# A state-space scan with attention beside it: direction borders joined, row buffers doubled, jobs started two steps earlier

## The chip, the cores and the metric

One core of one Trainium2 chip runs the whole program. The time is device microseconds from the start of the program to its end, lower is better; several executions are timed and the median counts. One further execution is profiled.

## The reference, cut to what matters

The input is eight images of 96 x 48 x 48 in float32. Two residual branches follow each other on every image:

```
x = x + L0(groupnorm(x))      # in_proj, depthwise conv, GELU, 4-direction selective scan, layernorm, gate, out_proj
x = x + L1(groupnorm(x))      # qkv, depthwise conv, 8-head attention over 2304 tokens, out_proj

# the scan of L0, for each of 4 directions k, 192 channels d, 16 states n, 2304 steps t:
delta = softplus(dt_w[k] @ dts + dt_b[k])
h[d,n] = h[d,n] * exp(delta[d] * A[k,d,n]) + delta[d] * u[d] * B[n]
y[d]   = sum_n h[d,n] * C[n]
# directions 0 and 1 read the image by rows and by columns, 2 and 3 the same reversed; the four y are added
```

## The kernel before

The program is written by hand in five instruction streams (SyncE = SP, GpSimd = POOL, ScalarE = ACT, VectorE = DVE, TensorE = PE) with semaphores between them. Within a stream everything runs in the order written.

The loop over eight images (`batches`) runs in each pass the scan of image b (`directions`) together with the attention of image b - 1, and then `back`, which does the layer norm, gate, qkv and the front part (projection and convolution) of image b + 2. The first image has no attention beside it, and after the last image its attention runs alone (`attention`).

A scan is 4 directions (kk), each of 72 steps, cut in 3 stretches (q) of 24 steps (t, BODY = 24). A direction is 24 channel tiles of 8 channels x 16 states = 128 partitions; each tile takes three steps (SPT = 3) of 768 columns. A step is: SP loads the delta rows, copied 16 times, five steps ahead (`load_delta`, L492); ACT takes their Exp (L1238); PE copies the three bf16 parts of delta * u to 128 partitions in PSUM (`broadcast_u`, L1803 and L1804); DVE multiplies by the B rows (`mult_b`, L1457) and scans (`scan_chunk`, L1478); POOL multiplies the states by the C rows (L1016); PE sums over the states (`sum_tile`, L1816), one third of a tile later; and every third step DVE takes a finished tile out of PSUM (`y_evacuate`, L1488 and L1490). The B and C rows of a direction lie in `rep`, three 768-column thirds each (`load_rep`, L511; `rep_third` names the slot: four slots for three thirds, so two of a direction's thirds overwrite slots of the direction before).

The two PSUM halves of `u_slot` and the two buffers `h_ring` bind the engines to within two steps of each other: PE's broadcast of step t waits for the scan of step t - 2.

In every step PE also does three attention score matmuls (`score`, L1896) into a ring of two PSUM banks (`ring_slots`, SCAN_RING = 2), ACT takes their Exp (L1251), and PE multiplies four of them at a time with the values (`values`, L1828). `step_scores` gives the score numbers of a step; in the first stretch after `back` they come six steps late, four a step. At steps 1 to 16 of a stretch the attention stretch before is finished (`leftover`: COPY_O 1, denominators 3 and 4, DIVIDE 5, projection 8, residual 16).

A stretch also prepares a third of the next direction's delta and delta * u in three jobs (JOBS = 3). A job is: a load of 12 + 128 rows (`load_job`, L562 and L563, or L567 and L568), a projection on PE (`job`, L1845 or L1849, which takes a bank of the same ring), four ACT passes (L1092 to L1100), six POOL passes (`job_split`), a store of delta (`store_delta`) and four stores of parts (`store_job`). LOAD_JOB = (0, 5, 11) are the steps at which SP issues the loads, JOB_START = (4, 9, 15) those at which PE projects; ACT_STAGES and POOL_STAGES count from there. Job 1 uses the second half of the buffers, jobs 0 and 2 the first half.

At the end of a direction the order written out is: PE does the last six sum groups (`directions`, after the stretches), DVE takes out the last two tiles, and only then the next direction's first step comes; SP waits for the last broadcast, loads `st` (L480) and then thirds 1 and 2 of the next rows, each when POOL has finished the third that it overwrites, and after directions 1 and 3 issues the y stores (`store_y`, L519). When an image's scan is entered (`enter`), SP stores the q and k parts and loads the rows among these stores, the B rows after `a_s3`, the C rows after `v_tr`.

In `start` the first direction's nine jobs are prepared one after another: load, delta store, part stores, and then the next load.

## Time and profile before

| | |
|---|---|
| median of 3 executions | 10107.55 us (10105.56 to 10118.18) |
| span of the profiled execution | 10102.8 us |
| busy share of the span: PE, DVE, ACT, POOL | 78%, 72%, 64%, 60% |
| DMA | 1534.77 MB, 152 GB/s over the span |
| granted TensorE clock, mean | 0.828 |

The profiled span begins with some 307 us of start-up, then eight scans of some 900 us with some 280 us of `back` between them, and ends with some 630 us of the last image's attention. Times in the views are in us from the span's start. A line in square brackets behind an instruction is the idle time of its engine before it, and what ended that.

### The profile page before, as it was taken

The page shows a single profiled execution, that of the slowest core. Times are in us where ns is not written, and L with a number is a line of the kernel's source. Part 1 is how long each engine was busy: PE and PEld are TensorE (multiplying, and loading weights), DVE is VectorE, ACT ScalarE, POOL GpSimd, SP SyncE. Part 2 cuts the span into 40 slices and gives each one's busy share as a digit, 9 for nine tenths or more (in the row PEclk, how much of TensorE's full clock was granted, in tenths as well). Part 3 has the DMA queues.
Part 4 walks back from the last instruction along what each step waited for, and adds up shares of the span by engine and source line. Part 5 has one row for each costly group of instructions (what it writes and reads, how often), then busy time and mean ns, then how long its engine had stood idle before and what let it go on. Part 6 is the DMA issues. An engine that isn't in the chain of part 4 may idle for free.

```text
span 10102.8 us, 176447 instructions
## 1 busy us (share of the span) xinstructions
PE 7866.5 (78%) x54736; PEld 2569.1 (25%) x54736; DVE 7322.5 (72%) x6576; ACT 6466.3 (64%) x11830; POOL 6076.6 (60%) x4450
## 2 busy tenths in 40 slices
PE   5576668888788887888778887888878884888768
PEld 2122222222222232222322222222222221222212
DVE  1788848886688866888488875888668895889620
ACT  2343348775577746777477764877468783777578
POOL 0677627774477735777267763877448783777310
PEclk7565579897898978998788987988789995989789
DMA  2556525654356625565256552565345652565300
GB/s 62 165 182 196 182 72 185 190 187 126 123 187 186 186 86 165 186 187 175 74 185 191 186 162 87 187 192 181 113 137 187 193 184 79 187 189 181 109 27 20
DMA packets 767149, 1534.77 MB, mean 152 GB/s; under 512 B 85304, under 2 KB 411428, under 8 KB 757232
## 3 DMA queue, kind: packets, MB, share of 16 engines
q1 hardware_dynamic: 761584, 1520.71, 48.2%
q8 instruction: 471, 7.72, 0.3%
q14 instruction: 486, 3.98, 0.1%
q10 hardware_dynamic: 4608, 2.36, 0.1%
HBM read 1270.29 MB, written 252.44 MB: 151 GB/s over the span
## 4 chain that ended last, share of the span: by engine, by line
PE 37%; issue 19%; DVE 14%; ACT 11%; DMA 9%; POOL 5%; SPq 4%; ACTq 1%; DVEq 0%; POOLq 0%
PE ps L1896 7%; DMA job_u<-u_scratch 6%; PE ps L1828 6%; PE ps L1762 5%; PE ps L1816 5%; ACT probs_buf L1251 4%; DVE rings L1478 4%; DVE ps L1457 3%; DVE job_buf L1478 3%; POOL hc_buf L1016 2%; PE ps L1803 2%; PE ps L1845 1%; PE ps L2012 1%; ACT rings L1238 1%; PE ps L2011 1%
## 5 line engine op out<-in xcount | busy, mean ns | idle before, releaser
L1251 ACT ACTIVATE probs_buf<-ps 128x384 f32<-128x384 f32 x6912 | 3151.0, 491 | 1168.1 <-PE ps L1896 1102.9
L1016 POOL TENSOR_TENSOR hc_buf<-rings,rep 128x768 f32<-128x768 f32 x1152 | 2094.0, 1818 | 1220.6 <-DVE rings L1478 794.6
L1896 PE MATMUL ps<-qp_buf,kp_buf 108*128 108x384 bf16 x6912 | 2282.3, 351 | 616.4 <-ACT probs_buf L1251 283.2
L1016 POOL TENSOR_TENSOR hc_buf<-job_buf,rep 128x768 f32<-128x768 f32 x1152 | 2094.8, 1818 | 979.1 <-DVE job_buf L1478 970.1
L1457 DVE TENSOR_TENSOR ps<-ps,rep 128x768 f32<-128x768 f32 x2304 | 2175.9, 944 | 506.6 <-PE ps L1804 383.3
L1828 PE MATMUL ps<-probs_buf,v_buf 128*13 128x384 f32 x13824 | 1571.1, 529 | 75.0 <-DVE att_buf L1496 43.9
L1816 PE MATMUL ps<-hc_buf,sum_states 128*32 128x144 f32 x24576 | 1496.8, 331 | 145.0 <-POOL hc_buf L1016 111.3
L1803 PE MATMUL ps<-st_buf,pick_channel 96*128 96x512 bf16 x2304 | 1005.5, 436 | 588.4 <-DVE rings L1478 231.0
L1478 DVE TENSOR_TENSOR_SCAN job_buf<-rings,ps 128x768 f32<-128x768 f32 x768 | 1368.4, 1782 | 100.5 <-ACT rings L1238 55.2
L1896 PEld LDWEIGHTS ps<-qp_buf,kp_buf 108*128 108x128 bf16 x6912 | 648.5, 97 | 3087.2 <-ACT probs_buf L1251 2132.5
L1238 ACT ACTIVATE st_buf<-st_buf,a_cols 128x768 f32<-128x768 f32 x1152 | 1062.2, 927 | 88.0 <-DMA st_buf<-delta_scratch 87.8
L1238 ACT ACTIVATE rings<-rings,a_cols 128x768 f32<-128x768 f32 x1152 | 1065.9, 927 | 79.8 <-DMA rings<-delta_scratch 79.7
L1816 PEld LDWEIGHTS ps<-hc_buf,sum_states 128*32 128x32 f32 x24576 | 565.7, 118 | 1033.6 <-issue 926.6
L1478 DVE TENSOR_TENSOR_SCAN rings<-st_buf,job_buf,ps 128x768 f32<-128x768 f32 x384 | 696.2, 1813 | 79.8 <-POOL hc_buf L1016 28.5
L1478 DVE TENSOR_TENSOR_SCAN rings<-rings,job_buf,ps 128x768 f32<-128x768 f32 x384 | 696.1, 1813 | 53.4 <-ACT rings L1238 4.0
L1478 DVE TENSOR_TENSOR_SCAN job_buf<-st_buf,rings,ps 128x768 f32<-128x768 f32 x384 | 695.4, 1811 | 43.2 <-POOL hc_buf L1016 2.2
L1804 PE MATMUL ps<-st_buf,pick_channel 96*128 96x256 bf16 x2304 | 701.0, 304 | 0.0
L1478 DVE TENSOR_TENSOR_SCAN rings<-st_buf,ps 128x768 f32<-128x768 f32 x384 | 672.7, 1752 | 34.8 <-ACT st_buf L1238 20.8
L339 POOL TENSOR_TENSOR rep<-rep,job_buf 96x1152 f32<-96x1152 f32 x128 | 333.3, 2623 | 461.4 <-ACT job_buf L323 461.4
L1092 ACT ACTIVATE job_buf<-ps,dt_bias_a 128x384 f32<-128x384 f32 x192 | 111.3, 580 | 554.0 <-PE ps L1845 553.8
L1803 PEld LDWEIGHTS ps<-st_buf,pick_channel 96*128 96x128 bf16 x2304 | 231.9, 101 | 896.3 <-DVE rings L1478 304.2
L1845 PE MATMUL ps<-job_d,dt_proj_a 12*128 12x384 f32 x384 | 212.7, 639 | 243.4 <-DMA job_u<-u_scratch 243.4
(196 smaller groups left out, 7851.1 us busy)
## 6 DMA issues: line engine op xcount, KB each, us to landing
st_buf<-delta_scratch SPq DMA_DIRECT2D x1152, 384.0 KB
rings<-delta_scratch SPq DMA_DIRECT2D x1152, 384.0 KB
part_scratch<-job_buf SPq DMA_DIRECT2D x1152, 72.0 KB, 3.2
st_buf<-part_scratch SPq DMA_DIRECT2D x192, 432.0 KB, 6.9
rep<-xd_scratch SPq DMA_DIRECT2D x192, 384.0 KB
job_u<-u_scratch SPq DMA_DIRECT2D x192, 192.0 KB
delta_scratch<-job_buf SPq DMA_DIRECT2D x192, 192.0 KB, 4.8
qp_buf<-qk_scratch SPq DMA_DIRECT2D x864, 36.0 KB
```

The source lines that it names most:

```text
L339: pool.tensor_tensor(dst, dst, tmp[i % 3], ALU.add).then_inc(s["tap_added"], 1)
L1016: pool.tensor_tensor(hc[tile % 2][:, chunk(kk, v)], h_ring[t % 2], rep_third(1, kk, v), ALU.mult).then_inc(s["hc_ready"], 1)
L1238: act.activation(da_ring[t % RD], da_ring[t % RD], ACT.Exp, scale=a_cols[:, bass.ds(q * (2 * TG) + (k * NG * TG + t // SPT), 1)])\
L1251: act.activation(probs[(m % 2) * HG + h], bank(slots["score", p]), ACT.Exp, scale=SCALE)\
L1457: dve.tensor_tensor(u_slot(t), u_slot(t), rep_third(0, kk, t % SPT), ALU.mult)\
L1478: dve.tensor_tensor_scan(o, d0, d1, init, ALU.mult, ALU.add).then_inc(s["h_ready"], 1)
L1762: ins = pe.matmul(square(bank(2 + i, p)), conv_w[i][:, tap * p:(tap + 1) * p], window(pads[i][:, :], tap, 8), start=(tap == 0), stop=(tap ...
L1803: pe.matmul(u_slot(t, 0, 512), pick(t), src[:, 0:512], start=True, stop=True)
L1804: pe.matmul(u_slot(t, 512, SC), pick(t), src[:, 512:SC], start=True, stop=True).then_inc(s["ubc"], 1)
L1816: ins = pe.matmul(ps[32 * j:32 * j + 32, BANK_Y, 0:YP], sum_states[:, 32 * i:32 * i + 32], hc[T % 2][:, col:col + YP], start=(i == 0), sto ...
L1828: ins = pe.matmul(ps[32 * h:32 * h + 13, BANK_PV, 0:PC], v_cols[:, m * HEADS + hg * HG + h, :], probs[(m % 2) * HG + h], start=(m == 0), s ...
L1896: pe.matmul(bank(slots["score", p]), k_parts[:, h, m * 128:(m + 1) * 128], q_ring[:, (kk * NS + q) % 2, h, :], start=True, stop=True).then ...
```

## The change

- `load_job` of job 0 is issued at step 20 of the stretch before (`load_next_job`), the other two at steps 2 and 9; JOB_START becomes (2, 7, 13), so that every stage of a job moves two steps forward.
- `rep` grows from 8 to 12 thirds: every direction has slots that the direction before doesn't use. The six loads of the next direction's rows stand at steps 4, 7, 10, 13, 16 and 19 of stretch 1, without the waits for POOL. The first direction's rows are loaded in `before_enter`, after `g_ready`, no longer among the part stores of `enter`.
- The last six sum groups and the last two evacuations of a direction are done in the first steps of the next one, as at a border between two stretches; only the fourth direction keeps its own end.
- `load_st(kk, 1)` and the third key load move from the end of a direction to steps 2 and 3 of the next stretch; the y stores of direction 1's last stretch to steps 5 to 8 of the next; `y_stored` becomes three semaphores.
- In `start`, job 1 is loaded with job 0, and job 2 before the part stores of job 0.
- `step_scores` reads SCORES_AT, whose entries are 3 t, as PER_STEP * t was. `dynamic_dma_scratch_size` is set to 1024.

The core of the diff:

```diff
-LOAD_JOB = (0, 5, 11)
-JOB_START = (4, 9, 15)
+SCORES_AT = tuple(3 * t for t in range(25))
+REP_STEPS = (4, 7, 10, 13, 16, 19)
+ST_STEP = 2
+LOAD_JOB = (20, 2, 9)
+JOB_START = (2, 7, 13)
...
-        rep = sb("rep", [128, 2 * (SPT + 1) * SC])
+        rep = sb("rep", [128, 4 * L])
...
-            slot = j * (SPT + 1) + (i - kk) % (SPT + 1)
+            slot = ((kk + 1) % 2 * 2 + j) * SPT + i
...
+            def load_next_job(b, kk, q, more):
+
+                if q + 1 == NS:
+                    if kk + 1 == K and not more:
+                        return
+                    b, kk, q = (b, kk + 1, 0) if kk + 1 < K else (b + 1, 0, 0)
+                else:
+                    q = q + 1
+                if kk + 1 < K:
+                    load_job(b, b * K + kk + 1, KS_ORDER[kk + 1], q, 0)
+                elif more:
+                    load_job(b + 1, (b + 1) * K, KS_ORDER[0], q, 0)
...
+                    if t == LOAD_JOB[0]:
+                        load_next_job(b, kk, q, more)
...
+                    if kk == 2 and q == 0 and 5 <= t < 9:
+                        sp.wait_ge(s["y_ev"], kidx * NT)
+                        store_y(1, NS - 1, 4 * (t - 5), 4 * (t - 4))
...
+                    if same and q == 1 and t in REP_STEPS:
+                        third, j = divmod(REP_STEPS.index(t), 2)
+                        load_rep(b, kk + 1, third, (j,))
+                    if q == 0 and kk and t == ST_STEP:
+                        sp.wait_ge(s["ubc"], kidx * DSTEPS)
+                        load_st(kk, 1)
...
-                elif same:
-                    sp.wait_ge(s["ubc"], (kidx + 1) * DSTEPS)
-                    load_st(kk + 1, 1)
-                    for c in range(1, SPT):
-
-                        sp.wait_ge(s["hc_ready"], (kidx + 1) * DSTEPS - (SPT - c))
-                        load_rep(b, kk + 1, c)
...
                 for q in range(NS):
-                    for j in range(JOBS):
-                        load_job(0, 0, KS_ORDER[0], q, j)
+                    load_job(0, 0, KS_ORDER[0], q, 0)
+                    load_job(0, 0, KS_ORDER[0], q, 1)
+                    store_delta(0, 0, q, 0)
+                    load_job(0, 0, KS_ORDER[0], q, 2)
+                    store_job(0, 0, q, 0)
+                    for j in range(1, JOBS):
                         store_delta(0, 0, q, j)
                         store_job(0, 0, q, j)
...
-                sp.wait_ge(s["a_s3"], (b - 1) * 2 + 1)
-                apart(sp)
-                load_rep(b, 0, 0, (0,))
...
+                sp.wait_ge(s["g_ready"], b * NPC)
                 apart(sp)
                 for i in range(SPT):
-                    load_rep(b, 0, i, (1,))
+                    load_rep(b, 0, i)
...
-                    for T in (2 * TG - 2, 2 * TG - 1):
-                        y_evacuate(kidx, NS - 1, T, kk % 2)
+                    if kk + 1 == K:
+                        for T in (2 * TG - 2, 2 * TG - 1):
+                            y_evacuate(kidx, NS - 1, T, kk % 2)
...
                     elif not first:
                         sum_tile(kidx, q - 1, T + 2 * TG, i)
+                    elif kk:
+                        sum_tile(kidx - 1, NS - 1, T + 2 * TG, i)
...
-                    for n in range(8 * TG - 6, 8 * TG):
-                        sum_tile(b * K + kk, NS - 1, n // 4, n % 4)
+                for n in range(8 * TG - 6, 8 * TG):
+                    sum_tile(b * K + K - 1, NS - 1, n // 4, n % 4)
...
-    nc = bacc.Bacc("TRN2", target_bir_lowering=False, num_devices=1)
+    nc = bacc.Bacc("TRN2", target_bir_lowering=False, num_devices=1, dynamic_dma_scratch_size=1024)
```

## Rows read from the trace of the kernel before

**Rows 1.** Windows: us, busy of PE, PEld, DVE, ACT, POOL, PEclk, DMA share, GB/s.

```profile
4333.20:4417.80 84.60, 64.51 (x512) 19.73 (x512) 65.43 (x56) 59.36 (x114) 56.53 (x43) 0.86 0.59 184
4417.80:4490.60 72.80, 62.68 (x534) 19.33 (x533) 65.43 (x58) 58.57 (x112) 58.91 (x45) 0.93 0.60 188
...
9388.00:9455.00 67.00, 57.76 (x524) 17.49 (x524) 64.72 (x58) 53.15 (x99) 45.69 (x26) 1.00 0.48 156
...
3874.00:4786.00 912.00, 757.50 (x6336) 235.10 (x6336) 787.56 (x683) 694.43 (x1324) 703.93 (x525) 0.90 0.59 185
```

**Rows 2.** Waits of DVE, fourth image's scan, 3873.5 to 4785: total, times, longest.

```profile
DVE ps L1457 <- PE ps L1804: 42.7, 24, 9.3
DVE ps L1457 <- DMA rep<-xd_scratch: 19.8, 7, 6.2
...
DVE rings L1478 <- POOL hc_buf L1016: 4.7, 2, 4.1
```

**Rows 3.** Timeline of DVE, border of directions 1 and 2: start, us, idle before.

```profile
4332.13 0.31 DVE L1488 TENSOR_TENSOR y_acc<-ps,y_acc 128x144 f32<-128x144 f32 x1 [4.03 <-PE ps L1816]
...
4340.99 0.97 DVE L1457 TENSOR_TENSOR ps<-ps,rep 128x768 f32<-128x768 f32 x1 [5.31 <-DMA rep<-xd_scratch]
```

**Rows 4.** Timeline of PE at the same border.

```profile
4329.92 2.15 PE L1816 MATMUL ps<-hc_buf,sum_states 128*32 128x144 f32 x32 [4.11 <-POOL hc_buf L1016]
...
4344.90 1.39 PE L1834 MATMUL ps<-att_buf,pick_den 128*128 128x384 f32 x2
...
4356.83 1.64 PE L1845 MATMUL ps<-job_d,dt_proj_a 12*128 12x384 f32 x2 [8.26 <-DMA job_u<-u_scratch]
```

**Rows 5.** Timeline of DVE, border of two stretches of one direction, and step 5.

```profile
4418.25 0.29 DVE L1490 COPY y_acc<-ps 128x144 f32<-128x144 f32 x1
...
4435.85 0.96 DVE L1457 TENSOR_TENSOR ps<-ps,rep 128x768 f32<-128x768 f32 x1 [4.26 <-PE ps L1804]
```

**Rows 6.** Timeline of DVE where the fourth image's scan is entered.

```profile
3886.28 1.81 DVE L1478 TENSOR_TENSOR_SCAN rings<-st_buf,job_buf,ps 128x768 f32<-128x768 f32 x1 [4.06 <-POOL hc_buf L1016]
...
3904.21 0.31 DVE L1490 COPY y_acc<-ps 128x144 f32<-128x144 f32 x1 [6.47 <-PE ps L1816]
```

**Rows 7.** Waits of DVE, last image's scan, 8573 to 9470.

```profile
DVE ps L1457 <- PE ps L1804: 31.6, 21, 9.1
...
DVE ps L1457 <- DMA rep<-xd_scratch: 16.1, 8, 4.1
```

**Rows 8.** Chain that ended last, third image: start, us, what.

```profile
2766.30 10.69 DMA job_u<-u_scratch
```

**Rows 9.** Timeline of SP's queue behind the border of directions 1 and 2.

```profile
4336.84 12.90 SPq L519 DMA_DIRECT2D y_scratch<-y_acc  x16
...
4351.51 0.37 SPq L563 DMA_DIRECT2D job_u<-u_scratch  x1
```

**Rows 10.** Waits of PE, fourth image's scan, 3873.5 to 4785.

```profile
PE ps L1896 <- ACT job_buf L1094: 23.0, 35, 1.3
```

**Rows 11.** Timeline of SP's queue in start-up, third stretch of jobs.

```profile
232.07 0.35 SPq L562 DMA_DIRECT2D job_d<-xd_scratch  x1
...
256.10 0.32 SPq L567 DMA_DIRECT2D job_d<-xd_scratch  x1
...
269.04 3.98 SPq L511 DMA_DIRECT2D rep<-xd_scratch  x6
```

**Rows 12.** Timeline of DVE in start-up, the same jobs.

```profile
238.71 0.56 DVE L354 TENSOR_TENSOR job_buf<-job_buf 128x384 f32<-128x384 f32 x1 [8.54 <-ACT job_buf L1100]
...
241.53 0.56 DVE L375 TENSOR_TENSOR job_buf<-job_buf 128x384 bf16<-128x384 f32 x1
...
263.81 0.56 DVE L354 TENSOR_TENSOR job_buf<-job_buf 128x384 f32<-128x384 f32 x1 [9.70 <-ACT job_buf L1100]
```

**Rows 13.** DMA queues of the page: packets, MB, share of 16 engines.

```profile
q1 hardware_dynamic: 761584, 1520.71, 48.2%
```

**Rows 14.** Costliest groups of the page: busy, mean ns, idle before and its releaser.

```profile
L1251 ACT ACTIVATE probs_buf<-ps 128x384 f32<-128x384 f32 x6912 | 3151.0, 491 | 1168.1 <-PE ps L1896 1102.9
...
L1092 ACT ACTIVATE job_buf<-ps,dt_bias_a 128x384 f32<-128x384 f32 x192 | 111.3, 580 | 554.0 <-PE ps L1845 553.8
```

More of the change, by code:

```diff
@@ L91, in step_scores @@
         return range(4 * max(t - LATE, 0), 4 * max(t + 1 - LATE, 0))
-    return range(PER_STEP * t, PER_STEP * (t + 1))
+    return range(SCORES_AT[t], SCORES_AT[t + 1])
 def ring_slots(att, prev, prep, scan=True):
@@ L270, in build @@
         ks_loaded = [sem(f"ks_loaded{i}") for i in range(SPT)]
+        y_stored = [sem(f"y_stored{i}") for i in range(NS)]
         def piece(c):
@@ L691, in stretch @@
                 nb, nk = (b, KS_ORDER[kk + 1]) if same else (b + 1, KS_ORDER[0])
-                if same and q == 1:
-                    if kk:
-                        sp.wait_ge(s["hc_ready"], kidx * DSTEPS)
-                    load_rep(b, kk + 1, 0)
+                if same and q == 1 and kk:
+                    sp.wait_ge(s["hc_ready"], kidx * DSTEPS)
+                    apart(sp)
+                if q == 1 and kk == 0 and ab is not None:
+                    sp.wait_ge(s["v_tr"], (ab + 1) * 5)
+                    apart(sp)
                 for t in range(BODY):
@@ L757, in stretch @@
                     load_st(kk, 2 * q + 3)
-                elif same:
-                    sp.wait_ge(s["ubc"], (kidx + 1) * DSTEPS)
-                    load_st(kk + 1, 1)
-                    for c in range(1, SPT):
-                        sp.wait_ge(s["hc_ready"], (kidx + 1) * DSTEPS - (SPT - c))
-                        load_rep(b, kk + 1, c)
-                elif more:
+                elif not same and more:
                     store_job(kidx + 1, 0, NS - 1, 2)
-                if turn:
-                    next_keys(ab, i, 2)
             def store_part(b, o, r):
@@ L858, in directions @@
                     stretches(sp, lambda q, first: stretch(b, kk, q, ab, more))
[L859 to L861 removed]
+                sp.wait_ge(s["y_ev"], (b + 1) * K * NT)
+                store_y(K - 1, NS - 1, 0, 8)
             def store_out(ab):
@@ L882, in back @@
                     front_step(fb, 0, 19)
-                sp.wait_ge(s["y_stored"], (b + 1) * (2 * NS * 256))
-                apart(sp)
+                for q in range(NS):
+                    sp.wait_ge(y_stored[q], (b + 1) * 512)
+                    apart(sp)
                 sp.dma_start(y[0], y_dram[0, 0:DA, :]).then_inc(s["y_loaded"], 16)
@@ L1011, in stretch @@
                                 pool.wait_ge(rep_loaded[1][v], 16 * (kidx + 1))
-                            if v == 0 and not (first and tile < 2):
+                            if v == 0 and not (first and kk == 0 and tile < 2):
                                 pool.wait_ge(s["hc_used"], kidx * (NG * TG) + q * (2 * TG) + (tile - 1))
@@ L1464, in scan_chunk @@
                 dve.wait_ge(s["da_ready"], X + 1)
-                if not (first and t < 2):
+                if not (first and kk == 0 and t < 2):
                     dve.wait_ge(s["hc_ready"], X - 1)
-                if not (first and t == 0):
+                if not (first and kk == 0 and t == 0):
                     dve.wait_ge(s["h_ready"], X)
@@ L1799, in broadcast_u @@
                 X = kidx * DSTEPS + q * BODY + t
-                if not (first and t < 2):
+                if not (first and kk == 0 and t < 2):
                     pe.wait_ge(s["h_ready"], X - 1)
```

40 lines of the change are left out of this document (20 added, 20 removed).

## Prediction

> **What bounds the kernel now.** I read the busy shares first: no engine is full. Then the windows by stretch [rows 1]: in the fourth image's scan, 912.0 us, DVE works 787.6, more than any other engine, and the same 65.4 in a stretch of 84.6 us as in one of 72.8; what differs between stretches is how long DVE stands. The last stretch of the last image, which has attention but neither jobs nor a next direction, takes 67.0 us: there PE, ACT and POOL keep up and the step is DVE's multiply and scan alone. So a scan without other waits would take some 12 x (65.6 + 2.3) = 815 us, and 97 us of each are waits. The waits of DVE [rows 2], and the timelines at the places where they stand, say which.
>
> - *Border of two directions* [rows 3, 4]: PE's last four sum groups wait 4.11 us for POOL's last products, and DVE stands 4.03 us before it takes out the last tile; then the first multiplies wait for rows, here 5.31. At a border of two stretches [rows 5] the same evacuation comes without a gap.
> - *Step 5 of a stretch* [rows 2, 4, 5]: PE stands at step 4 in front of job 0's projection until its load has landed (8.26 us here), and DVE's next multiply, whose broadcast is queued behind that projection, is late. Of the 42.7 us in 24 waits for PE, the eleven at step 5 hold 38, the other 13 some 4.
> - *Entering a scan* [rows 6]: POOL waits for the C rows (4.06), then PE for the first keys (6.47).
>
> **The change part by part**, against the profiled execution of 10102.8 us; the median of the runs is 4.75 above it.
>
> *Sums carried over the border.* They are the same instructions, at steps 0, 2 and 3 of the next stretch, where at every other border they already stand; the analog is that border [rows 5], so the gap goes. 8 images x 3 borders x 4.0 = 97 us. The carried evacuations cost their 0.3 us before and after.
>
> *Rows in slots of their own.* The waits for rows are 19.8 us a scan [rows 2]. One of 6.2 is at the entry, where PE's first broadcast comes about as late: I count it as nothing (bounds 0 and 6). The rest is 13.6, of which 12.0 at the borders. With 12 in six images, and as an estimate 10 in the last (16.1 with the entry [rows 7]) and 9 in the first: 91 us. The loads move past no wait of POOL any more, but they stand in SP's queue and in the DMA rings in stretch 1: six issues of some 0.5 us each, three steps apart, and 393 kB each, that is 2.1 us at the 184 to 188 GB/s there [rows 1], ahead of the next delta, which is loaded five steps (14 us) before its use. Hidden, as long as that lead lasts.
>
> *The entry.* The C rows are there: 4.06 + 1.6 of rows, 7 times = 40 us. The keys: their load is issued by SP at step 3, so it moves with the steps, and some 2.4 MB of rows no longer stand ahead of it; of the 6.47 I take half, 7 x 3.2 = 23 us (bounds 0 and 45). The rows now load during `back`, where they delay the odd stores; ACT has some 13 us of slack for these, so 0 (bound: +3 us, 7 times).
>
> *Job 0 loaded at step 20 and used at step 2.* SP issues it after the scan of step 19; PE needs it after that of step 0: five steps, 14 us, against some 11 before, and in front of the border's `st` load instead of behind it. The load's landing took 10.7 us in the chain [rows 8], and behind direction 1 it wasn't even issued until 16 y stores had taken 12.9 us [rows 9]; job 2, loaded four steps ahead in the middle of a stretch, leaves no wait of this kind at its own step. So I take the step-5 waits as gone: 38 x 6 = 228 us; in the last image, which has three stretches fewer with jobs, 27 of its 31.6 [rows 7]; in the first, whose waits are mixed with those on the front's convolutions, 19 (bounds 0 and 30). Together 274. The Trainium skill ("DMA: Bandwidth & Descriptors", Anatomy of one DMA) fits a DMA alone as 2.0 us + bytes / 436 GB/s, stated for the path by GpSimd; for these 197 kB that is an estimate of 2.4 us. By it a load four steps ahead is never late for its own sake, so moving it would bring nothing and the time would be 9850. The row, 10.7 us, differs, and the row decides: the load waits in line.
>
> *The same jobs two steps earlier.* All four ACT passes and six POOL passes now stand at steps 2 to 10 (job 0), beside denominators (3, 4) and DIVIDE (5), past which job 0 has moved. POOL has two operations of 1.0 us more at step 5, against slack of a step; nothing. ACT and PE share the two-bank ring: a score of PE that waits for a job's Relu stood 35 times for 23.0 us, 0.66 each, and most of that is hidden [rows 10]. With the waits gone there is less time to catch up, so I put back 0.5 us in each of 84 stretches: 42 us (bounds 0 and 0.66 x 3 x 84 = 166).
>
> *Start-up.* A stretch's three jobs take 269.0 - 232.1 = 37.0 us [rows 11]. After: job 0's first operation on DVE comes 6.6 us after its load is issued, and its six operations take 3.4 [rows 12], up to 242.1; job 1, already loaded, follows at once, up to 245.5; job 2's load is issued when the second of job 0's operations is done, at 239.9, and needs 7.7 us more, as there (256.1 to 263.8) [rows 11, 12], so it is done at 251.0, and with the stores the next stretch starts at 252.9. That is 20.8 us instead of 37.0, three times: 48 us.
>
> *The rest.* The moved `st` and key loads and the y stores are issued at steps 2 to 8, four stores of 0.4 to 0.8 us a step, at most a step's length of 2.8 us; the deltas behind them have five steps. The y stores' new semaphores are waited for at step 6, a stretch later: nothing. SCORES_AT gives the same numbers as before: nothing. No row shows the scratch, and the loads run in a hardware queue [rows 13]: nothing.
>
> Sum: 97 + 91 + 40 + 23 + 274 + 48 - 42 = 531 us. 10102.8 - 531 + 4.75 = 9577, say **9575 us**, 5.3% less. A scan would take some 845 us, 30 above the 815 that DVE alone needs.
>
> **The rivals.**
>
> 1. *Job 0 still lands late.* For it: in front of a new direction's stretch the `st` load, and in stretch 1 the row loads, are in the same line, and SP must first pass the waits of step 19 (for part stores issued a step before). Against it: job 2's example. Half of the step-5 waits stay, at step 3: 9575 + 137 = 9712. If all of them stay, because something else than the load's place in line makes PE late there, 9575 + 274 = 9850.
> 2. *The moved row loads hold up the deltas.* The Trainium skill (same page, Queues, rings and completion order) has each DMA engine take the descriptors of a ring in order, so a load moved forward delays all that is issued behind it; the late load behind the y stores agrees with it [rows 9]. The bytes stay the same, in less time, some 197 GB/s instead of 185. If each of the six loads costs its 2.1 us at ACT: 6 x 2.1 x 24 = 302, so 9877. Against it: the lead of 14 us, and a DMA share of 0.59 [rows 1].
> 3. *More comes off.* The clock granted was 0.86 in the stretch with the longest waits and 1.00 in the last [rows 1], so part of it stood at 1.2 GHz instead of 2.4; with the gaps gone PE is earlier everywhere, nothing needs to be put back and the key wait goes whole: 9575 - 42 - 23 = 9510, with the entry's wait for rows 9470.
> 4. *Slower than before: the ring locks at steps 2 to 4.* If job 0, the denominators and six scores of steps 2 and 3 went strictly one after another through two banks, each passing from PE to ACT and back, DVE would stand for PE's 1.64 + 1.39 [rows 4] and ACT's four job passes of some 0.55, two of 0.5 and six Exps of 0.49 [rows 14], together 9.2 us, in each of 84 stretches: 773 instead of the 42 put back, so 9575 + 731 = 10306. It decides from 6.8 us a stretch on (573 / 84). Against it: the same job beside the denominators' Exp at step 4 costs under 1 us now [rows 10].
> 5. *It doesn't do what it says*: SP comes to step 20 so late that the load is issued where it was, and the sums wait for POOL all the same. Then about 10100. The border of two stretches speaks against it [rows 5].
>
> **How the numbers follow.** Forecast (9530 to 9640) 0.60; more comes off (9450 to 9530) 0.13; job 0 still late (9640 to 9800) 0.16; all of job 0's waits stay, rows hold up deltas, or the ring costs 3 to 6 us a stretch (9800 to 10085) 0.06; no change 0.02; slower 0.03. The range 9490 to 9700 holds the forecast, most of the second and about half of the third. A measurement of this kernel tells 0.2%, 20 us, from no change: faster 0.95, same 0.02, slower 0.03.
>
> **What would show it.** Right: at a direction's border the evacuation of the last tile stands without idle time, no wait for rows in the scan, step 5 without a wait for PE, the scan's window near 845 us with DVE's busy time unchanged near 788, and the first multiply of the first scan near 259 instead of 307. Wrong step by step: waits for PE at steps 3 and 4 (rival 1), ACT's Exp of the deltas waiting for DMA in stretch 1 (rival 2), PE's scores waiting for ACT's Relu for much more than 23 us a scan (rival 4). The forecast is wrong as a whole if the waits of DVE only change their places and the scan stays over 890 us.

## The result, and the profile after

The changed kernel takes 10018.7 us (median of 4 runs, 9999.4 to 10035.3) beside 10106.6 us of the kernel before (10090.4 to 10118.2): a ratio of 0.9906, 95% interval 0.9883 to 0.9928. It is faster by 0.9%, not by the 5.3% forecast, and the time lies 319 us above the upper end of the range. The profiled execution spans 10002.2 us, 100.6 us less than before.

Where the span went, taken from the start of the first multiply and the end of the last scan step of each image, in the profiled execution of each kernel:

| part of the span, us | before | after | difference | forecast |
|---|---|---|---|---|
| up to the first multiply | 307.2 | 256.0 | -51.2 | -48 |
| eight scans | 7267.4 | 7152.4 | -115.0 | -483 |
| seven stages between scans | 1895.1 | 1958.3 | +63.2 | 0 |
| from the last scan on | 633.2 | 635.5 | +2.3 | 0 |

The forecast for the scans is the sum 97 + 91 + 40 + 23 + 274 less the 42 put back, 483. Two things are to be explained: the 368 us that the scans didn't give, and the 63 us by which the stages between them grew.

First the windows of the changed kernel (us, busy of PE, PEld, DVE, ACT, POOL, granted clock, DMA share, GB/s): two neighbouring stretches of the fourth image, a last stretch without jobs, the fourth image's scan.

```profile
4081.90:4155.00 73.10, 63.17 (x532) 19.42 (x531) 65.60 (x58) 58.49 (x111) 58.93 (x44) 0.93 0.61 207
4155.00:4228.00 73.00, 63.85 (x486) 18.93 (x485) 61.67 (x55) 55.66 (x105) 54.92 (x42) 0.84 0.60 186
9299.60:9366.70 67.10, 57.95 (x512) 17.34 (x511) 65.12 (x59) 51.65 (x96) 45.65 (x26) 0.95 0.40 130
...
3775.90:4687.00 911.10, 784.88 (x6338) 236.43 (x6336) 789.23 (x681) 699.38 (x1326) 702.68 (x525) 0.88 0.59 183
```

Beside [rows 1]: the scan is as long as it was (911.1 for 912.0), DVE's work is the same (789.2 for 787.6), and a stretch without jobs is as short as it was (67.1 for 67.0). But TensorE is busy for 784.9 us where it was for 757.5, with the same number of matmuls (6338 for 6336), at a granted clock of 0.88 for 0.90: the same work takes 27 us more, since more of it runs at the lower of the clock's two levels.

What was to go did go. The waits of DVE in that scan, after (total, times, longest), and its timeline at a direction's border and at the first multiply:

```profile
DVE ps L1479 <- PE ps L1832: 53.1, 39, 5.3
DVE y_acc L1512 <- PE ps L1844: 17.1, 13, 4.9
DVE job_buf L1500 <- ACT rings L1260: 10.4, 20, 0.8
DVE y_acc L1510 <- PE ps L1844: 10.2, 10, 2.2
DVE rings L1500 <- ACT rings L1260: 9.5, 11, 0.9
```

```profile
4004.74 0.94 DVE L1479 TENSOR_TENSOR ps<-ps,rep 128x768 f32<-128x768 f32 x1
4005.59 0.30 DVE L1512 COPY y_acc<-ps 128x144 f32<-128x144 f32 x1
4006.16 1.75 DVE L1500 TENSOR_TENSOR_SCAN rings<-st_buf,ps 128x768 f32<-128x768 f32 x1 [0.28 <-issue]
...
255.98 0.97 DVE L1479 TENSOR_TENSOR ps<-ps,rep 128x768 f32<-128x768 f32 x1 [34.86 <-PE ps L1832]
```

No wait for rows is left (19.8 us in [rows 2]), the border's evacuation at 4005.59 stands without a gap (4.03 in [rows 3]), and the first multiply starts at 256.0 (forecast: near 259). In place of the 42.7 us in 24 waits of [rows 2] stand 53.1 in 39, shorter and more of them. Where, says a sum over the timeline: DVE's idle time at each step, mean over the stretches 2 to 12 of the images 2 to 7 (66 stretches; the first of an image, which has the entry, is left out).

| us a stretch | step 1 | step 3 | 4 | 5 | 8 | 9 | 14+15 | 23 | all steps |
|---|---|---|---|---|---|---|---|---|---|
| before | 0.81 | 0.13 | 0.14 | 3.43 | 0.13 | 0.48 | 0.19 | 1.21 | 9.45 |
| after | 0.00 | 2.02 | 0.85 | 0.15 | 1.35 | 1.57 | 0.85 | 0.13 | 8.84 |

Steps 1 (rows), 5 (job 0) and 23 (border) are empty, and steps 3, 4, 8, 9, 14 and 15 have taken their place: the steps right behind each job's new place at 2, 7 and 13.

What happens there. TensorE's timeline at the start of the stretch at 4155 (start, length, what, idle before), and under it DVE's:

```profile
4155.77 0.62 PE L1924 MATMUL ps<-qp_buf,kp_buf 108*128 108x384 bf16 x2
4157.96 0.34 PE L1924 MATMUL ps<-qp_buf,kp_buf 108*128 108x384 bf16 x1 [1.57 <-ACT probs_buf L1273]
4158.15 0.39 PE L1831 MATMUL ps<-st_buf,pick_channel 96*128 96x512 bf16 x1
...
4158.97 1.01 PE L1873 MATMUL ps<-job_d,dt_proj_a 12*128 12x384 f32 x2
4159.91 0.50 PE L1924 MATMUL ps<-qp_buf,kp_buf 108*128 108x384 bf16 x1
4160.34 0.71 PE L1844 MATMUL ps<-hc_buf,sum_states 128*32 128x144 f32 x8
4161.48 0.50 PE L1924 MATMUL ps<-qp_buf,kp_buf 108*128 108x384 bf16 x1 [0.43 <-ACT job_buf L1116]
4161.91 1.48 PE L1856 MATMUL ps<-probs_buf,v_buf 128*13 128x384 f32 x8
...
4163.62 0.63 PE L1831 MATMUL ps<-st_buf,pick_channel 96*128 96x512 bf16 x1
...
4165.03 1.61 PE L1862 MATMUL ps<-att_buf,pick_den 128*128 128x384 f32 x2
```

```profile
4164.50 0.97 DVE L1479 TENSOR_TENSOR ps<-ps,rep 128x768 f32<-128x768 f32 x1 [0.57 <-PE ps L1832]
4167.25 0.31 DVE L1510 TENSOR_TENSOR y_acc<-ps,y_acc 128x144 f32<-128x144 f32 x1 [1.79 <-PE ps L1844]
...
4170.94 1.81 DVE L1500 TENSOR_TENSOR_SCAN rings<-rings,job_buf,ps 128x768 f32<-128x768 f32 x1 [0.87 <-ACT rings L1260]
```

At step 1 TensorE has neither partial sums nor values; with two scores out it stands 1.57 us until ScalarE has emptied a bank of the ring. A moment later its matmuls run at 1.2 GHz: a score lasts 0.50 us for 0.34, eight sums 0.71 for 0.45, eight values 1.48 for 0.84. And now come job 0 (1.01), both sums, values, and at step 3 the denominators (1.61). The broadcast of step 3 starts 5.5 us after that of step 2, where a step has 2.8. The sums of step 3 are late, DVE stands 1.79, and ScalarE's Exp for the next scan is late by 0.87.

The wait of 1.57 us is longer than usual, since here ScalarE itself had stood for a delta's load:

```profile
4156.59 0.94 ACT L1260 ACTIVATE st_buf<-st_buf,a_cols 128x768 f32<-128x768 f32 x1 [0.60 <-DMA st_buf<-delta_scratch]
```

In most of the 66 stretches the wait at step 1 is 0.87 us, and over 1.2 in only 11% of them. The kernel before has it too, 0.86 us at the same step. What is new is the work that follows it at once. Over the same 66 stretches the broadcast of step 3 (the second of its two matmuls, 0.42 us for 0.27) ran at the lower level in 77%, that of step 6 in 55%, that of step 8 in 48%; before it was 55% at step 3, where DVE stood 0.13 us, 94% at step 5, right behind the wait for job 0's load, and none at step 8. The clock is hardly low more often than before, in some three broadcasts a stretch both times; it is low at fuller steps. DVE's idle time goes with it: at step 8 of the changed kernel it is 2.20 us in the 32 stretches whose broadcast is at the lower level and 0.55 in the other 34; at step 3 it is 2.18 in 51 and 1.49 in 15, so that there something else counts as well. That the fall of the clock comes with such waits the rows show; that it costs time had to be tried.

In the stage behind a scan, ScalarE's copies of the odd chunks (idle time before them, by what ended it), and SP's queue ahead of them:

```profile
L1234 ACT COPY y_acc<-ps x42: 479/479/480, 141.7 to 7347.9; 128x384 f32<-128x384 f32 x42
its engine sat idle before it (us, times) until:
  PE ps L1761: 90.7, 35
  DMA xd_scratch<-y_acc: 66.6, 6
```

```profile
2513.67 6.11 SPq L516 DMA_DIRECT2D rep<-xd_scratch  x6
...
2524.62 18.47 SPq L654 DMA_DIRECT2D xd_scratch<-y_acc  x4
```

Before, the copies waited for TensorE alone (83.4 us, 40 times) and the four stores took 13.95 us in the queue at the same place. Now six copies, one in each of six images, wait 66.6 us for a store: each is the fourth of its image and needs the buffer that the first one's store still reads. That is about the 63 us.

### The profile page after: what moved, and what is told of

It reads as the page before. It is cut to its first block, busy times and chain, and to the rows that moved or that the text cites. A ratio compares the mean times of both kernels' runs of the same rounds, so it can differ in the third digit from the quotient of the medians.

```text
span 10002.2 us, 176695 instructions
## 1 busy us (share of the span) xinstructions
PE 8044.3 (80%) x54736; PEld 2582.7 (26%) x54736; DVE 7343.9 (73%) x6576; ACT 6487.4 (65%) x11830; POOL 6064.1 (61%) x4450
## 4 chain that ended last, share of the span: by engine, by line
PE 40%; issue 21%; DVE 17%; ACT 11%; DMA 4%; POOL 4%; SPq 2%; ACTq 1%; DVEq 0%; POOLq 0%
PE ps L1924 8%; PE ps L1856 7%; PE ps L1844 6%; DVE rings L1500 5%; PE ps L1790 5%; DVE ps L1479 4%; ACT probs_buf L1273 4%; DVE job_buf L1500 4%; PE ps L1831 2%; PE ps L2042 1%; POOL hc_buf L1038 1%; PE ps L2041 1%; ACT rings L1260 1%; PE ps L1873 1%; ACT job_buf L1116 1%
## 5 line engine op out<-in xcount | busy, mean ns | idle before, releaser
L1844 PE MATMUL ps<-hc_buf,sum_states 128*32 128x144 f32 x24576 | 1543.0, 336 | 44.3 <-DVE y_acc L1510 33.7
L1009 POOL TENSOR_TENSOR att_buf<-att_buf 128x384 f32<-128x384 f32 x96 | 95.9, 999 | 446.4 <-ACT att_buf L1287 446.4
L1649 DVE TENSOR_SCALAR y_acc<-ps 96x1152 f32<-96x1152 f32 x32 | 43.3, 1354 | 432.1 <-PE ps L2086 432.0
```

Source lines behind the costliest of these rows:

```text
L1844: ins = pe.matmul(ps[32 * j:32 * j + 32, BANK_Y, 0:YP], sum_states[:, 32 * i:32 * i + 32], hc[T % 2][:, col:col + YP], start=(i == 0), sto ...
```

## The experiments

Three questions: whether the scans' 368 us are the jobs' new place, whether job 0's load was ever worth 274 us, and whether the clock is a cause. A time is compared with the changed kernel by the ratios to the kernel before, which ran on the same chip each time. The last two columns are from the profiled execution of each kernel: the eight scans, and VectorE's idle time in the same 66 stretches.

| kernel | us | ratio to before, 95% | eight scans | idle a stretch |
|---|---|---|---|---|
| changed kernel | 10018.7 | 0.9906 (0.9883 to 0.9928) | 7152.4 | 8.84 |
| jobs at 4, 9, 15 again | 9797.3 | 0.9689 (0.9666 to 0.9713) | 6960.8 | 6.62 |
| rows behind the odd stores | 9983.4 | 0.9869 (0.9848 to 0.9890) | 7191.3 | 8.89 |
| leftover two steps later | 9931.9 | 0.9820 (0.9804 to 0.9836) | 7066.3 | 7.70 |
| scores in another rhythm | 9869.0 | 0.9756 (0.9736 to 0.9775) | 7028.5 | 7.16 |
| before, with the early load alone | 9975.7 | 0.9875 (0.9856 to 0.9895) | 7133.5 | 7.81 |
| four more broadcasts at step 1 | 9948.9 | 0.9851 (0.9834 to 0.9867) | 7075.1 | 7.84 |
| four more broadcasts at step 19 | 10001.0 | 0.9890 (0.9866 to 0.9915) | 7135.7 | 8.61 |
| job 0 at step 1 | 9769.2 | 0.9675 (0.9659 to 0.9691) | 6925.9 | 6.06 |
| all five groups in steps without sums | 9789.0 | 0.9688 (0.9672 to 0.9704) | 6944.7 | 6.10 |
| job 0 at 1, rows split | 9763.7 | 0.9658 (0.9642 to 0.9674) | 6944.2 | 6.06 |
| the same and scores in another rhythm | 9716.4 | 0.9612 (0.9596 to 0.9628) | 6896.5 | 5.53 |
| the same, rhythm changed at steps 1 to 8 only | 9811.5 | 0.9699 (0.9676 to 0.9722) | 6996.3 | 6.76 |

**The jobs back in their places, all else as changed.**

```diff
-LOAD_JOB = (20, 2, 9)
-JOB_START = (2, 7, 13)
+LOAD_JOB = (22, 5, 11)
+JOB_START = (4, 9, 15)
```

> The changed kernel with one part undone: the jobs start again at steps 4, 9 and 15 of a stretch instead of 2, 7 and 13, and their loads are issued at steps 22 (of the stretch before), 5 and 11. Job 0's load is still early. Theory 1 (place): the 5.5 to 6 us of new idle time in each of some 84 stretches come from jobs that now stand one step ahead of the denominators (step 3) and the projection (step 8), where they stood one step behind; a scan falls from some 905 us to some 850 us, and the kernel takes 9550 to 9700 us. Theory 2 (no slack): the places don't matter, a stretch pays for its jobs wherever they stand, and the idle time appears at steps 4, 5 and 9 to 10 instead; 9950 to 10060 us. Between the two, the loss would be part place and part something else.

9797 us: 219 us come off (0.9906 - 0.9689 of 10107), about half of what the theory of the place wanted (319 to 469) and far more than no slack allows. Idle time at steps 3, 4, 8 and 9 falls from 2.02, 0.85, 1.35 and 1.57 to 0.14, 0.13, 0.13 and 0.54; TensorE's busy time in the fourth scan from 784.9 to 758.2. Two things hold the rest back. At step 5 stay 1.57 us (before: 3.43), though in the fourth scan no projection of job 0 waits for its load. And a wait comes up that the kernel before doesn't have in its scans and the changed one hardly has, TensorE's broadcast at the border waiting for `st` (waits of PE, whole kernel; the 44.5 and 39.5 are one wait each in start-up):

```profile
PE ps L1831 <- DMA st_buf<-part_scratch: 121.0, 23, 44.5
```

```profile
PE ps L1831 <- DMA st_buf<-part_scratch: 43.7, 6, 39.5
```

The first row is of this kernel, the second of the changed one. That is 76.5 us in the scans for 4.2, so 72.3 us that the shift saves. The likely reason, not tried by itself: with the sums carried over, the next direction starts earlier, and the parts of jobs at steps 9 and 15 come too late for its `st` load. So the jobs' new place costs the scans 7152.4 - 6960.8 + 72.3 = 264 us, and pays back 72.3 of them. (VectorE itself stands 56 us longer at these borders, which makes it 248.)

**The leftover two steps later, jobs where the change puts them.**

```diff
-COPY_O, DEN_MM, DEN_LN, DEN_EXP, DIVIDE, PROJ_MM, PROJ_EV, RESIDUAL = 1, 3, 3, 4, 5, 8, 8, 16
+COPY_O, DEN_MM, DEN_LN, DEN_EXP, DIVIDE, PROJ_MM, PROJ_EV, RESIDUAL = 1, 5, 5, 6, 7, 10, 10, 18
```

> The changed kernel with the jobs left at steps 2, 7 and 13, and the previous stretch's leftover work moved two steps later instead (denominators at 5 for 3, their logarithm and exponential at 5 and 6, the division at 7, the projection at 10 for 8, the residual at 18), so that jobs stand one step behind or ahead of it as they did in the kernel before. Theory 1 (place): what costs is the neighbourhood, not the step's number; the time falls as with the jobs moved back, to 9560 to 9720 us. Theory 2 (no slack, or the steps 2 and 7 themselves): 9950 to 10060 us.

9932 us, 87 less than the changed kernel: just under the second theory's lower end and far from the first. Step 3 falls from 2.02 to 1.15, step 8 from 1.35 to 0.92, while step 15 rises to 1.28 from 0.62. The neighbours are a part; jobs at 2 and 7 are late without them too.

**The scores in another rhythm.**

```diff
-SCORES_AT = tuple(3 * t for t in range(25))
+FEW, MANY = (2, 3, 7, 8, 13, 14), (1, 5, 10, 16, 19, 22)
+SCORES_AT = tuple(3 * t - sum(f < t for f in FEW) + sum(m < t for m in MANY) for t in range(25))
```

> The changed kernel with the scores in another rhythm: two instead of three at the steps where a job's matmuls stand and the step behind each (2, 3, 7, 8, 13, 14), four at steps 1, 5, 10, 16, 19 and 22; 75 in a stretch as before. Theory 1 (TensorE and ScalarE are overfull in those steps): half or more of the 5.5 to 6 us of a stretch go, 9600 to 9800 us. Theory 2 (the chain between the job, ScalarE and TensorE makes the delay, not the amount of work): under 60 us come off, 9950 to 10020 us, or the four-score steps add idle time of their own and it is slower.

9869 us, 152 less than the changed kernel and between the two theories: the load of single steps matters, though a score loads ScalarE as well as TensorE, and the run doesn't tell these two apart. Steps 4, 8 and 9 fall to 0.13, 0.51 and 0.77, while step 14 rises to 0.81 from 0.23; step 3 stays at 2.07, and at 3 the broadcast is at the lower level in 86% of the stretches. What stands ahead of step 3 is not touched by it.

**Job 0's early load alone, on the kernel before.**

```diff
-LOAD_JOB = (0, 5, 11)
+LOAD_JOB = (22, 5, 11)
...
-                    if prep and t in LOAD_JOB:
+                    if prep and t in LOAD_JOB[1:]:
                         load_job(nb, kidx + 1, nk, q, LOAD_JOB.index(t))
+                    if t == LOAD_JOB[0]:
+                        load_next_job(b, kk, q, more)
...
+                    load_job(0, 1, KS_ORDER[1], 0, 0)
```

> The kernel before with one part of the change alone: job 0's operands are loaded at step 22 of the stretch before instead of at step 0; the jobs stay at steps 4, 9 and 15, the row slots and the borders stay as they were. The theory of the prediction: the whole 274 us of step 5's waits come off, 9815 to 9860 us. The rival, that a job costs some 1.5 us of step 5 even with its load in time (six of eleven stretches of the kernel before show 1.3 to 1.7 us there beside five with 2.7 to 9.7 us): 274 less 84 times 1.5, so about 150 us come off, 9930 to 9980 us.

9976 us, 132 off by the medians and 126 by the ratio, near the rival's 150 and half of the 274. TensorE's projection of job 0 waits for its load nowhere in the scans any more; in the kernel before it waited 182.6 us over the eight scans, in 56 stretches. (In the mean over six images it is five stretches that show 1.3 to 1.7 us at step 5, and six that show 2.7 to 9.7; the expectation has the two counts the wrong way round.) The costliest group of DVE's multiplies, the kernel before and this one (busy, mean ns, idle before and what ended it):

```profile
L1457 DVE TENSOR_TENSOR ps<-ps,rep 128x768 f32<-128x768 f32 x2304 | 2175.9, 944 | 506.6 <-PE ps L1804 383.3 <-DMA rep<-xd_scratch 121.2
```

```profile
L1473 DVE TENSOR_TENSOR ps<-ps,rep 128x768 f32<-128x768 f32 x2304 | 2176.5, 945 | 339.4 <-PE ps L1820 225.0 <-DMA rep<-xd_scratch 112.1
```

Step 5 goes from 3.43 to 1.59 us a stretch and no lower. So some 1.5 us of the wait were never the load's: they stay when the job at step 4 has its operands there. And this one part, alone, is faster than the whole change by 0.3% (9976 for 10019; the intervals overlap).

**The rows of the next image behind the odd stores.**

```diff
 def before_enter(b, fb):
-    sp.wait_ge(s["g_ready"], b * NPC)
-    apart(sp)
-    for i in range(SPT):
-        load_rep(b, 0, i)
...
         for i in (4, 5):
             store_odd(fb, i)
+    sp.wait_ge(s["g_ready"], b * NPC)
+    apart(sp)
+    for i in range(SPT):
+        load_rep(b, 0, i)
```

> The changed kernel with the six row loads of the next image's direction 0 queued on SP behind the odd chunks' stores of the stage after the scan, not ahead of them. Theory 1 (queue): the stage after the scan is some 10 us longer in each of six images because the loads of 6.1 us stand ahead of four stores of 18.5 us, so that ScalarE's copy of odd chunk 3 waits 9.6 us instead of 2.7; moved behind, 40 to 60 us come off, 9955 to 9980 us. Theory 2: the stores are late for another reason, or the loads are then late for the first multiply: within 15 us of the changed kernel's time.

9983 us, 37 off. The stages between scans fall from 1958.3 to 1888.6, less than before the change, and no copy waits for a store any more; but scans now begin with a wait for GpSimd's first products, whose C rows are now late (DVE's waits for POOL, whole kernel, the changed one and this one):

```profile
DVE rings L1500 <- POOL hc_buf L1038: 4.4, 4, 3.0
```

```profile
DVE rings L1500 <- POOL hc_buf L1038: 54.1, 9, 10.4
```

So the queue theory holds for the stores, and about half of the gain is taken back where the rows are used (scans of 7191.3 us for 7152.4).

**Four broadcasts more at step 1, and the control at step 19.** The copies compute the same values again into the same place; the control has `t == 19` in the last line.

```diff
-            def broadcast_u(kidx, kk, q, t, first):
+            def broadcast_u(kidx, kk, q, t, first, again=0):
...
-                pe.matmul(u_slot(t, 0, 512), pick(t), src[:, 0:512], start=True, stop=True)
+                for n in range(1 + again):
+                    pe.matmul(u_slot(t, 0, 512), pick(t), src[:, 0:512], start=True, stop=True)
...
-                        broadcast_u(kidx, kk, q, t, first)
+                        broadcast_u(kidx, kk, q, t, first, 4 if prep and prev and t == 1 else 0)
```

> The changed kernel with four more copies of the first half of the broadcast matmul at step 1 of every stretch that has jobs (about 0.9 us of TensorE's time, same result), where TensorE otherwise waits 1.57 us for ScalarE before a score and then runs the job of step 2 and the broadcast of step 3 at 1.2 GHz in 77% of the stretches. If the fall of the clock is a cause of the lost time: the share of slow broadcasts at step 3 falls, TensorE's busy time falls in spite of the added work, and 40 us or more come off, 9880 to 9980 us. If it is only a companion: 10000 to 10060 us, the added work hidden or paid.

> The control of the run with four more broadcasts at step 1: the same four copies (about 0.9 us of TensorE's time) at step 19 of the same stretches, a step without partial sums whose broadcasts are all at 2.4 GHz in the changed kernel. If the gain came from where TensorE stood idle before its clock fell, nothing comes off here: the changed kernel's time within 20 us, or some us more. If any added work on TensorE lifts the clock: 30 to 70 us come off as with step 1.

With more work at step 1 the kernel takes 9949 us, 56 less than the changed kernel by the ratios; with the same work at step 19, where nothing waits, 16 less, which is within what these runs can tell. The intervals of the two (0.9834 to 0.9867 and 0.9866 to 0.9915) just touch. TensorE at step 1 and 2 of a stretch with the added work:

```profile
4063.14 1.25 PE L1832 MATMUL ps<-st_buf,pick_channel 96*128 96x512 bf16 x5
4064.23 0.27 PE L1833 MATMUL ps<-st_buf,pick_channel 96*128 96x256 bf16 x1
4064.34 0.49 PE L1925 MATMUL ps<-qp_buf,kp_buf 108*128 108x384 bf16 x2
4065.25 0.34 PE L1925 MATMUL ps<-qp_buf,kp_buf 108*128 108x384 bf16 x1 [0.42 <-ACT probs_buf L1273]
...
4066.67 0.91 PE L1874 MATMUL ps<-job_d,dt_proj_a 12*128 12x384 f32 x2
4067.51 0.34 PE L1925 MATMUL ps<-qp_buf,kp_buf 108*128 108x384 bf16 x1
4067.78 0.45 PE L1845 MATMUL ps<-hc_buf,sum_states 128*32 128x144 f32 x8
4068.72 0.34 PE L1925 MATMUL ps<-qp_buf,kp_buf 108*128 108x384 bf16 x1 [0.49 <-ACT job_buf L1116]
4068.99 1.48 PE L1857 MATMUL ps<-probs_buf,v_buf 128*13 128x384 f32 x8
```

The wait for ScalarE is 0.42 us, here and in most stretches, instead of the usual 0.87 (the expectation has the 1.57 of the one stretch shown above); the scores and sums of step 2 run at 2.4 GHz, and the clock falls later, at the values of 4068.99. Broadcasts at the lower level at step 3: 52% for 77%; with the control 76%. Step 3's idle time: 1.02 us for 2.02; with the control 1.83. And this one kernel tells its own stretches apart by the clock: at step 3 VectorE stands 1.76 us in the 34 with the broadcast at the lower level, 0.24 in the other 32. So the clock is a cause. Neither kernel tells how much of the 264 us it makes, since the added work costs something too and the steps 6 to 9 keep their falls (45% and 48% at 6 and 8).

**Job 0 at step 1, and all groups in steps without sums.**

```diff
-JOB_START = (2, 7, 13)
+JOB_START = (1, 7, 13)
```

> The changed kernel with job 0 at step 1 instead of 2; jobs 1 and 2 stay at 7 and 13, the denominators at 3, the projection at 8. Step 1 is one of those without partial sums (every third step). Theory 1a (the job must not meet the partial sums and the denominators in two adjoining steps): the 2.9 us at steps 3 and 4 fall to 1 us or less while those at 8 and 9 (3.2 us) stay: 120 to 170 us come off, 9840 to 9900 us. Theory 1b (any two of job, denominators and projection within a few steps cost the same): within 50 us of the changed kernel.

> The changed kernel with all five extra matmul groups of a stretch in the steps that have no partial sums: jobs at 1, 7 and 13, denominators at 4 (for 3), projection at 10 (for 8), what follows them moved as far. Theory 1a (TensorE's load of single steps decides): most of the 5.5 to 6 us of a stretch go, a scan takes 850 us or less, 9580 to 9720 us. Theory 1b (the chain of waits between ScalarE and TensorE in the two-slot ring decides): no better than with the jobs moved back, 9780 us or more.

The first takes 9769 us, 233 off by the ratios, more than the theory of the load by steps gave it. It fills the empty place of step 1 with work that was to be done anyway: step 3 and 4 fall to 0.94 and 0.25, step 8 too (0.23, from 1.35), and the fourth scan's window is

```profile
3709.50:4579.00 869.50, 751.26 (x6338) 230.91 (x6336) 787.93 (x681) 697.62 (x1327) 703.76 (x525) 0.92 0.60 192
```

33.6 us less for TensorE than in the changed kernel. The second, with denominators and projection moved into the steps without sums as well, takes 9789 us and gains nothing over the first: step 3 falls on to 0.46 and step 9 from 1.44 to 0.74, but step 8 rises to 0.74 and step 15 from 0.69 to 1.35. By its number that is theory 1b, yet with job 0 the place did count; for denominators and projection the steps without sums are not what decides, and neither theory tells the three groups apart.

**Together.** Rows split: the loads of the first third stay ahead of the odd stores, four go behind them. Then the rhythm of above fitted to job 0 at step 1: two scores at 1, 2, 7, 8, 13 and 14, four at 4, 5, 10, 16, 19 and 22; then that rhythm at 1, 2, 7 and 8 alone (four at 4, 5, 10 and 16).

```diff
-                for i in range(SPT):
-                    load_rep(b, 0, i)
+                load_rep(b, 0, 0)
...
                     for i in (4, 5):
                         store_odd(fb, i)
+                for i in range(1, SPT):
+                    load_rep(b, 0, i)
```

> Job 0 at step 1 (as in the run with that alone, 9769 us), and of the next image's six row loads only the first third's two stay ahead of the odd chunks' stores, four go behind the last of them. With all six behind, the stage after the scan gained some 60 us in six images but GpSimd's first multiplications by C lost 50.6 us waiting for late rows. If it is the queue on SP: the stores find a shorter queue and the first rows still come in time, so that 35 to 60 us come off, 9710 to 9735 us. If the four late loads are missed at steps 1 to 2 of the scan, or two ahead hold the stores up as six did: 9755 us or more.

> As the run before it in this list, with the scores in another rhythm: two at steps 1, 2, 7, 8, 13 and 14, four at 4, 5, 10, 16, 19 and 22. Theory 1a (TensorE's load of single steps decides): another 40 to 120 us come off the 9.1 us per scan at step 9's and 8 us at step 14 and 15's broadcast, 9600 to 9690 us. Theory 1b (with job 0 at step 1 the rest is the chain of waits between ScalarE and TensorE): within 30 us of the run before it.

> As the run with job 0 at step 1, the row loads split and the scores in another rhythm (9716 us), with the rhythm changed at steps 1, 2, 7 and 8 alone (two scores) and four at 4, 5, 10 and 16; three at 13 and 14. There the broadcast of step 14 was slow in 83% of the stretches and DVE waited 16 us a scan for it, against 6 us where the scores were even. If the two scores at 13 and 14 leave TensorE idle and let its clock fall: those 10 us a scan come back, 9640 to 9690 us. If the four scores at 16, 19 and 22 or the job itself make step 14 late: within 25 us of 9716.

The split brings 17 us by the ratios, less than expected (by its number the second case, 9755 or more), and the intervals overlap. The copies' wait for a store falls to 20.4 us, the stages to 1914.0, and DVE's waits for POOL's products are 29.9 us for 4.4: both halves of the queue pay (waits of ACT and of DVE):

```profile
ACT y_acc L1235 <- DMA xd_scratch<-y_acc: 20.4, 6, 4.5
...
DVE rings L1501 <- POOL hc_buf L1039: 29.9, 8, 7.2
```

The rhythm brings another 47, between its two theories, and with 9716 us and a ratio of 0.9612 this is the fastest kernel of the study. The last one was a miss for both theories: with three scores left at 13 and 14 it takes 9811 us. Its idle time at steps 14 and 15 is 3.07 us (2.25 with the full rhythm, 1.53 with even scores), and step 14's broadcast is at the lower level in 94% of the stretches. The wait goes with the clock: at step 14 VectorE stands 1.86 us in the 62 stretches with the broadcast at the lower level and 0.13 in the other 4; with the full rhythm it is 1.88 in 55 and 0.13 in 11. Why the clock falls there more often is open; what the run shows is that no step of the rhythm could be set by itself.

## Why the prediction was wrong

The gap is 430 us of the profiled spans: 10002.2 for the 10102.8 - 531 = 9571.8 forecast. It closes in three terms.

- **Sums over the border, rows, entry, start-up: right.** VectorE's waits by place, all images together, before and after: the evacuation at the directions' borders 94.5 us and none (forecast: 97 less), rows at these borders 87.2 and none (91 less), rows and C rows at steps 1 and 2 of the entry 38.0 and about 1 (40 less), the keys at step 6 of the entry 49.8 and 29.2 (23 less). Start-up gave 51 for 48. The sum fits too: with the jobs in their old places the scans fall by 306.6 us, and with the waits for `st` that this kernel has more of, 72.3 or 56, that is 363 to 379. The terms give 97 + 91 + 40 + 23 = 251, and the load as measured 134 (scans of 7267.4 and 7133.5 us): 385.
- **"So I take the step-5 waits as gone ... Together 274": the term was mis-sized.** It came to about 134 in the scans: 140 us missing. The prediction put all of the 38 us at step 5 down to the load [rows 2], because PE's projection waits for it in [rows 4]. TensorE's own waits in that scan said less. The kernel before, where the row is job 0's, and after, where the one wait left for a job's load is job 2's, at step 13:

```profile
PE ps L1845 <- DMA job_u<-u_scratch: 24.0, 7, 8.3
```

```profile
PE ps L1877 <- DMA job_u<-u_scratch: 1.1, 1, 1.1
```

  Seven of twelve projections waited, 24.0 us in all, and in the mean over six images five of eleven stretches had only 1.3 to 1.7 us at step 5: the job without a late load. Here the wait at the same step of every stretch had two parts, and the stretches where it was shortest showed the part that stays. The comparison with job 2, "leaves no wait of this kind at its own step", looked at the load, not at what the job itself does to the next step. What was left at step 5, 1.59 us a stretch with the load in time, had been hidden under the wait for the load.
- **"I put back 0.5 us in each of 84 stretches: 42 us": the step that failed.** The jobs two steps earlier cost 264 us in the scans by the run with the jobs back (248 with VectorE's count of the `st` waits); 42 + 228 = 270 is what the account needs, once 140 of the missing 368 are the load's. That is some 3 us a stretch, and 82 to 98 us over the upper bound of 166. The bound was taken from one wait, a score that stands for a job's Relu [rows 10], and that wait hardly grew (25.8 us for 23.0). What grew was the rest of TensorE's step: its busy time, by 27 us a scan at the lower clock, and the scores' waits for ScalarE's Exps (46.2 us for 39.5). The waits of PE in the fourth scan, after:

```profile
PE ps L1924 <- ACT probs_buf L1273: 46.2, 56, 3.0
PE ps L1924 <- ACT job_buf L1116: 25.8, 31, 1.7
PE ps L1831 <- DVE rings L1500: 22.6, 33, 2.3
```

  The bound would have had to come from the whole of TensorE's step, not from one wait between two engines: TensorE has 757.5 us of work in the 815 us that DVE alone needs [rows 1], so 0.2 us of slack a step in the mean, and a job of 1.64 us [rows 4] beside sums and values does not fit in that.
- **"The rows now load during `back` ... 0 (bound: +3 us, 7 times)": wrong, +63.** ScalarE's slack of some 13 us was that of its copies; the store that the fourth copy waits for did not have them. Six copies wait 66.6 us, 11 each; with two loads ahead it is 20.4 us, with none nothing.

The sum: 140 + 228 + 63 - 1 (3 less in start-up, 2 more at the end) = 430. The 228 are what the other terms leave; the run with the jobs back gives 206 to 222 for them.

**Of the rivals** none names what happened. The case of the forecast that holds it, "the ring costs 3 to 6 us a stretch", had 0.06 together with two others; the place came to some 3 us a stretch, and the 140 us that job 0 keeps come on top. Rival 1 would be read from waits for PE at steps 3 and 4, and there they are, but the load is not late: in no scan does TensorE's projection of job 0 wait for it. So that sign could not tell rival 1 from the ring, and was badly chosen. Rival 2 came, but small: ScalarE's Exps wait 5.0 us for deltas in the fourth scan, where they had not waited before, against 38 us a scan by its price. Rival 4 named the place, steps 2 to 4, but not the way: its sign, the scores' waits for a job's Relu, hardly moved, the cost was a third of its price, and part of it came by TensorE's clock, which it did not have. The third rival reckoned with the clock as a gain only: with the gaps gone TensorE would run faster. With the jobs in their old places it did, at a granted clock of 0.91 in the fourth scan for 0.90 before; with the jobs moved it ran slower, at 0.88.

Two sections of the Trainium skill bear on this. "TensorE: Matmul & The Clock Gate" (A second HAM failure mode: psum-queue depth-cycling) tells of a kernel that cycles through PSUM banks, stands for short times between groups of matmuls, and has its clock swing between both levels; the timelines above agree: behind a wait of 1.57 us for a bank of the two-bank ring the clock falls, and a score takes 0.50 us for 0.34. "DMA: Bandwidth & Descriptors" (Queues, rings and completion order) has descriptors of a ring consumed in order; the six, two and no row loads ahead of the odd stores agree, with 66.6, 20.4 and 0 us.

Open stay the clock's share in the 264 us, and why the clock falls more often at the last kernel's step 14. That the swing would go with a third bank in the ring was not tried.

## What to carry to other kernels

When a wait is to be removed, look at the same place in the rounds where it is shortest: what stands there may well stay, and only the difference come off. Before work is moved to an earlier step, add up the work that the engine has in that step and the next, at the clock it has there; here a step in which that engine waited was the better place (job 0 at step 1: 233 us better than one step later). And a load put forward in a queue has a price at the store behind it: ahead of the stores it cost ScalarE 66.6 us of waits, behind them its users 50 us more.

## What the runs showed of the hardware

More work can make a kernel faster: four matmuls per stretch whose result nobody needs, some 0.9 us each time, took 56 us off where they filled a wait of mostly 0.87 us, and nothing that these runs can tell where there was no wait. At the lower clock the same eight values' matmuls take 1.48 us instead of 0.84 and the same score 0.50 instead of 0.34. A step of 2.8 us with 2.6 us of TensorE's work in the mean (757.5 us in 288 steps) can go over its length at that clock: in the stretch shown, the broadcasts of steps 2 and 3 are 5.5 us apart.
